# A recommendation tower: the tenth field looked up by one-hots for the sixth pair too, an earlier one-hot, and another output bank and split of transfers at the end

**Profile.** How to read it: one execution, slowest core, us unless ns; L and a number is a source line. 1 busy time by engine, 2 the same in 40 slices (tenths; PEclk the granted TensorE clock), 3 DMA queues, 4 the chain that set the end, 5 groups by cost and what they waited for, 6 DMA issues and landing times.

```text
span 360.8 us, 8580 instructions
## 1 busy us (share of the span) xinstructions
PE 344.9 (96%) x3602; PEld 296.0 (82%) x3602; DVE 248.1 (69%) x256; ACT 178.1 (49%) x355; POOL 256.0 (71%) x278
## 2 busy tenths in 40 slices
PE   6967889999999999999999999999999999999997
PEld 5967788778888788777887888888887888898886
DVE  7899879995769674796757937496757949433120
ACT  1997647334543445333463354543463354554553
POOL 5777777777777777777777777777777777777320
PEclk9999999999999999999999999999999999999999
DMA  5992933432125321343113512144113412242210
GB/s 182 365 343 72 279 99 92 134 84 67 53 75 151 81 55 51 96 134 80 55 53 101 138 55 54 56 131 119 55 53 99 114 51 55 59 112 55 64 25 2
DMA packets 22096, 36.03 MB, mean 100 GB/s; under 512 B 6808, under 2 KB 15210, under 8 KB 22058
## 3 DMA queue, kind: packets, MB, share of 16 engines
q0 software_dynamic: 8704, 17.62, 18.0%
q1 hardware_dynamic: 13354, 17.86, 16.2%
HBM read 32.32 MB, written 0.01 MB: 90 GB/s over the span
## 4 chain that ended last, share of the span: by engine, by line
PE 83%; DVE 7%; issue 5%; DMA 3%; ACT 1%; SPq 1%; DVEq 0%
PE x_bank L723 18%; PE x_bank L728 16%; PE g_bank L771 15%; PE x_bank L802 10%; PE t_bank L743 7%; PE x_bank L817 7%; PE x_bank L790 4%; DMA table_raw<-tbl 3%; DVE onehot L518 3%; DVE table_lo L507 2%; DVE blocks L532 1%; PE t_bank L817 1%; PE g_bank L723 1%; PE g_bank L728 1%; PE x_bank L823 1%
## 5 line engine op out<-in xcount | busy, mean ns | idle before, releaser
L479 POOL DMA_INDIRECT rows<-tbl,index x268 | 253.3, 945 | 83.0 <-issue 79.2
L518 DVE TENSOR_TENSOR onehot<-ids,row_number 128x2048 fp32r<-128x2048 int16 (+3 forms) x85 | 179.5, 2170 | 14.3 <-PE x_bank L728 12.7
L723 PE MATMUL x_bank<-onehot,table_hi 128*128 128x512 f32 (+1 forms) x370 | 87.4, 364 | 6.8 <-DVE onehot L518 2.9
L646 ACT ACTIVATE features<-x_bank 128x512 f32<-128x512 f32 (+1 forms) x43 | 40.1, 932 | 87.0 <-PE x_bank L728 82.2
L728 PE MATMUL x_bank<-onehot,table_lo 128*128 128x512 f32 (+1 forms) x370 | 82.6, 351 | 0.0
L532 DVE COPY blocks<-g_bank 26x208 f32<-26x208 f32 x128 | 46.6, 364 | 50.3 <-PE g_bank L771 41.0
L723 PEld LDWEIGHTS x_bank<-onehot,table_hi 128*128 128x128 f32 x370 | 58.4, 189 | 21.9 <-issue 6.4
L728 PEld LDWEIGHTS x_bank<-onehot,table_lo 128*128 128x128 f32 x370 | 61.4, 189 | 9.8
L771 PEld LDWEIGHTS g_bank<-features 128*58 128x58 f32 x2048 | 57.7, 133 | 9.0 <-issue 4.3
L771 PE MATMUL g_bank<-features 128*58 128x52 f32 x2048 | 61.3, 217 | 2.4 <-ACT features L594 1.5
L606 ACT ACTIVATE blocks<-g_bank 26x208 f32<-26x208 f32 x128 | 43.3, 338 | 23.9 <-PE g_bank L771 21.3
(11 more groups left out here) (50 smaller groups left out, 128.5 us busy)
## 6 DMA issues: line engine op xcount, KB each, us to landing
ids<-ids_onehot SPq DMA_DIRECT2D x36, 128.0 KB, 3.2
rows<-tbl,index POOLq DMA_INDIRECT x268, 3.0
table_raw<-tbl SPq DMA_DIRECT2D x6, 512.0 KB, 12.4
table_raw<-tbl SPq DMA_DIRECT2D x4, 640.0 KB, 11.8
dense_feature<-dense_t SPq DMA_DIRECT2D x8, 128.0 KB, 2.8
dense<-dense_t SPq DMA_DIRECT2D x8, 128.0 KB, 2.5
w1z<-w_pairs SPq DMA_DIRECT2D x1, 768.0 KB, 5.0
z<-blocks SPq DMA_DIRECT2D x7, 78.0 KB
```

The lines of the kernel that those rows point to most:

```text
L479: pool.indirect_dma_start(out=rows[u][:, n, :], out_offset=None, in_=tables[GATHER_FIELDS[n]], in_offset=bass.IndirectOffsetOnAxis(ap=inde ...
L518: dve.tensor_tensor(onehot[c % ONEHOT_SLOTS][0:KROWS, 0:blocks_made * width].rearrange("p (t c) -> p t c", c=width), ids[0:KROWS, col:end_ ...
L646: act.activation(slots[:, at:at + SHIFT * len(pairs) - SHIFT + 1:SHIFT, :], lookup_sums(s, i).rearrange("d (h c) -> d h c", c=PAIR), ACT.C ...
L723: pe.matmul(sums, table_hi[k][0:KROWS, kt, :], onehot_block(c, kt), start=kt == 0, stop=False)
```

**Timings so far.**

- time, median of 3 (lowest to highest): 362.47 us (362.24 to 362.49)
- profiled execution: its own time, span: 362.56 us, 360.8 us
- TensorE matmul / weight load busy: 344.9 / 296.0 us
- VectorE / ScalarE busy: 248.1 / 178.1 us
- GpSimd busy, gathers: 256.0 us, 268
- granted TensorE clock: full in all slices
- chain that ended last: TensorE 83%, VectorE 7%, issue 5%, DMA 3%

**Computes.**

```python
# ids [2048, 26]; tbl_f [1000 to 125000, 128]; r_dense_output [2048, 128]
e = jnp.stack([tbl_f[ids[:, f]] for f in range(26)], axis=1)            # written out in the source
combined = jnp.concatenate([dense_output[:, None, :], e], axis=1)       # 27 features of 128
interactions = jnp.einsum('bfd,bgd->bfg', combined, combined)
iu, ju = jnp.triu_indices(27, k=1)
z = jnp.concatenate([dense_output, interactions[:, iu, ju]], axis=1)
h = jnp.concatenate([z, r_dense_output], axis=1)
h = jnp.maximum(h @ W_top1 + b_top1, 0.0)     # 512
h = jnp.maximum(h @ W_top2 + b_top2, 0.0)     # 256
y = h @ W_top3                                # 1
```

**Patch.** The sixth pair (number 5) joins the pairs whose tenth field is looked up: one more lookup of 256 columns, one gather and one transpose less in each of its two tiles. In the first pair, the one-hot of the fourth table is made before the third table is split, and no longer after it. For the seventh pair the output sums go to another PSUM bank, and the wait for their copy moves from the first layer of the eighth pair's first tile to just before the third layer of that tile. Of the last tile's nine packing transfers GpSimd issues five in place of four, and SyncE four in place of five.

```diff
-EXTRA_PAIRS = (3, 4)
+EXTRA_PAIRS = (3, 4, 5)
...
-POOL_SHIFTS = 4
+POOL_SHIFTS = 5
...
-    [(k, (6, 5)) for k in ODD_FIRST],
+    [(k, (6, 5)) for k in ODD_FIRST] + [(K1H, (5,))],
...
+        def y_sums(s):
+            if s == PAIRS - 2:
+                return t_bank[2][0:1, 0:2, :].rearrange("a f p -> a (f p)")
+            return x_bank[1][0:1, 0:PAIR]
...
             for k in range(K1H):
-                if k >= ONEHOT_SLOTS:
+                if k == ONEHOT_SLOTS - 1:
+                    make_onehot(ONEHOT_SLOTS)
+                elif k > ONEHOT_SLOTS:
                     make_onehot(k)
                 split_table(k)
...
-                act.activation(y_tiles(0, 2), unit_cols(x_bank[1][0:1, 0:PAIR]), ACT.Copy).then_inc(y_copied, 1)
+                act.activation(y_tiles(0, 2), unit_cols(y_sums(s)), ACT.Copy).then_inc(y_copied, 1)
...
-                pe.matmul(x_bank[1][0:1, 0:PAIR], ones[:, :], products[:, :], start=True, stop=True
+                pe.matmul(y_sums(n), ones[:, :], products[:, :], start=True, stop=True
                           ).then_inc(y_summed, 1)
...
                 layer1_dense(PAIRS - 1 + u, 0, u)
-                if u == 0:
-                    pe.wait_ge(y_copied, PAIRS - 1)
                 layer1_dense(PAIRS - 1 + u, 1, u)
                 layer1(PAIRS - 1 + u, range(M1), u)
                 if u == 1:
+                    pe.wait_ge(y_copied, PAIRS - 1)
                     layer3_of_tile(PAIRS - 1, y_bank[0])
```

**Effect.** Run time went up by 0.65%.

The changed kernel took 364.99 us (median of 6, 364.38 to 365.75) against 362.48 us before: ratio 1.0065, 95% interval 1.005 to 1.008. Slower, by 2.5 us, and above the forecast range. Its profiled execution took 364.64 us with a span of 362.7 us.

What follows compares the result with a forecast made beforehand. It took TensorE to set the pace where the change acts and gave the two saved gathers nothing. Lookup +2.2, start -0.9 and end -0.2 us summed to +1.1 us: 363.6 us, between 362.6 and 364.6 us.

Steps and rivals of the forecast that it cites:

- TensorE sets the pace there: Step filling the sixth pair's features: TensorE busy 38.99 of 39.10 us, so work added there lengthens the step.
- The lookup's price, +2.2 us: Sixth pair's filling: ten row blocks, twice multiplied, 1.20 + 1.20 us, less 0.22 us for two transposes: +2.2 us.
- room for the added one-hots: Same step: VectorE, busy 27.89 us, has room for about 2.8 us more of one-hots.
- The start, -0.9 us: First pair: the one-hot ahead of the third table's split partly fills VectorE's 1.36 us idle; 0.9 us passes to TensorE.
- The end, -0.2 us: First layer's second product waits 0.23 us for the copy of the outputs; another bank takes this away: -0.2 us.
- my rival on the other side: Whole kernel: pauseless gathers hold TensorE back; 2.5 us less of them lets start and end pay: 361.4 us; faster 0.08.

**Why the prediction was wrong.**

**The outcome.** The kernel became 2.5 us slower (364.99 against 362.48 us) because of the tenth field's lookup for the sixth pair, which gives TensorE twenty more products (2.38 us) and lets it run into waits for one-hots. With this lookup alone the kernel took 365.47 us against 362.73 us, +2.74 us; with all of the change but this lookup it took 362.42 us, -0.31 us. The direction was forecast, the size (+1.1 us) not. Of the 1.4 us between forecast and outcome, about 0.5 us belong to the lookup (forecast +2.2 us, measured +2.74 us) and 0.8 us to start and end, forecast at -1.1 us together and measured at -0.31 us; nearly all of that is the start.

**TensorE sets the pace there: right.** The lookup adds work to TensorE and takes gathers off GpSimd, and in the middle of the kernel only the first matters. The stretch around the filling grew from 24.62 to 27.66 us with the lookup alone, and later stretches gave back no more than the 0.11 us of the second saved transpose.

**The lookup's price, +2.2 us: too small.** Its twenty products took 2.38 us and each of the two saved transposes gave 0.11 us, one of them in this stretch, as forecast from like rows. Left out was that the fifth lookup shifts the transposes between the lookups: the eight behind the first one went away from there. TensorE then reached the next one-hots before VectorE had them, in batches of 0.98, 1.19 and 1.20 us in place of 0.91 to 0.94 us, together 0.65 us with a gap of 0.04 us; its weight loads waited 1.0 us for one-hots in this filling, and not at all in the kernel before. I had read VectorE's 27.89 us busy of 39.10 as room for the added one-hots; but within the filling VectorE began a one-hot of four blocks of 512 columns each 2.20 us (at 236.19, 238.39 and 240.59 us), and TensorE multiplies four such blocks in 1.83 us (0.92 + 0.91), so that only the transposes in between let VectorE keep up. With the transposes moved forward the stretch shrank by 0.41 us, to 27.22 us, and two of the three slow batches were gone. So the step that failed here is the reading of VectorE's average as room in a burst. What it cost isn't settled to the tenth: 0.65 us by the chain's batches, while with the transposes moved the lookup's whole price in the medians was 1.29 us (363.71 against 362.42 us) in place of 2.74 us. That is less than its products' 2.38 us, and what hid the rest isn't shown.

**The start, -0.9 us: the largest miss.** By making the fourth table's one-hot ahead of the third table's split I wanted to fill idle time of VectorE. I took 0.9 of the 1.36 us that one trace showed and passed all of it to TensorE. In the profiled executions the first feature products did begin 0.99 us earlier, but 0.38 us went in a gap of TensorE's queue among the second tile's transposes, 1.30 in place of 0.92 us. And the 0.99 us was that execution's, not the kernel's: the moved one-hot can't begin before TensorE's first lookup has freed its slot. In three of the five traces with the moved one-hot it waited for that, 0.25 to 1.15 us (the lookup began at 11.80 to 12.65 us there), and it costs the split that it delays 1.2 us. Over the five it began between 14.29 and 15.50 us and the feature products between 39.70 and 40.91 us, where the three traces of the old order had 40.58 to 41.04 us. With the one-hot moved alone the kernel took 362.61 against 362.73 us, ratio 0.9993 (0.9984 to 1.0002). I had the row that shows it, the idle time, but took its length for fixed, and didn't ask what the moved instruction itself waits for. The changed kernel's times spread over 1.4 us, which fits this; that it is the cause of all of the spread isn't shown, as only one of them has a trace.

**The end, -0.2 us: right in kind, its size open.** I had counted the wait that another output bank takes away. From the last tile's feature products on, the changed kernel takes 16.9 us and the old one 17.5 us. The wait taken away was 0.23 us of idle time, but behind it the two products took 0.49 us, where four in one batch now take 0.64 us. Here the wait cost its idle time and the lost overlap, 0.5 us. In the medians little more than the forecast is seen: start and end changed together gave 0.31 us, the start alone 0.12 us. Why the medians show less than the traces isn't shown.

**The gathers: my rival on the other side had a true core.** It said that gathers without a pause hold TensorE back, so that two fewer would pay. They don't hold TensorE in the traces of the kernel before and the changed one, but nearly in the former, which issues 268 without a pause, one each 1.25 us: the last tile's sixteenth was issued at 335.12 us and, by my estimate from the row of its transposes (eight from 337.79 us, 1.04 us long), needed 3.1 us later, while such gathers took 2.77 and 3.37 us to land in two other traces. With 8 of the 32 products taken out that only keep TensorE busy ahead of the first lookup, and the one-hot moved, TensorE was 1.9 us ahead for most of the kernel, waited 2.01 us for the last tile's sixteenth gather, and took 363.64 us against 362.75 us. So two gathers fewer, 2.5 us, move a bound that TensorE would meet only if it were faster, and the price of moving it, 3 us of TensorE, is more than those 2.5 us. By the Trainium skill, page "Perfetto Trace Analysis", section "DMA Instruction — SWDGE (GPSIMD)", such an instruction's slice ends with the making of descriptors and not with the movement; the trace agrees: a slice of 0.94 us, and 2.77 us until it landed.

Summed from the two traces: -0.59 us at the start, +3.01 us in the filling, -0.11 us at this pair's second tile, +0.17 us in the last pair's filling, -0.5 to -0.6 us at the end, is +1.9 us of span. (The two traced executions took 364.64 and 362.56 us, 2.1 us apart, where the medians are 2.5 us apart.) The +0.17 us I can't explain; with the lookup alone it was +0.03 us.

**What to carry to other kernels.**

When two engines run level from end to end, moving work from one to the other pays only by what the receiving one doesn't need; price the move on the engine that is on the path, and ask for a wait on the other before counting its saving. A producer with a low average load can still be the slower one within a burst: compare the rates inside the stretch, and look at what else (here transposes) gave it time. Before passing on an idle gap, ask what the instruction that is moved into it waits for, and look at a second execution.

**What the runs showed of the hardware.**

- TensorE's pace in the first microseconds: 3 to 4 products begun in a microsecond until 7 us in the changed kernel's trace and until 8 us in that with only the moved one-hot, then 5 to 7; single products of 792 ns, median 379 ns. That is about the ratio of TensorE's two levels, 1.2 and 2.4 GHz, but the column of the granted clock reads 1.00 all the while, so that it was the clock isn't shown. TensorE had been idle for 3.1 us ahead. By the Trainium skill, page "TensorE: Matmul & The Clock Gate", Part 1 (The HAM clock gate), the array starts at the lower level, activity releases it, and the moment varies from run to run; the durations agree, the clock column does not show it. Between the traces with the moved one-hot and the same 32 products ahead, the first lookup began at 11.80 to 12.65 us.
- A gap in TensorE's queue that no semaphore explains: 0.92 to 1.30 us among the second tile's transposes, always after ten of them, in all six traces with 32 products ahead of the first lookup. In each of them the trace has recorded 343 products when it begins. With 24 products ahead (16 instructions fewer, as each has its weight load) the new order had a gap of 0.23 us, 8 products further on in the program, among the next lookup's products, and that is again behind 343 products; the old order had none. So in seven traces its place goes by the count of instructions and not by what they do; what it is, and what sets its length, stays open. With 24 products ahead the second tile's products began 1.5 to 1.9 us ahead of the kernel before.
- A stretch in which TensorE is busy for 27.50 of 27.63 us can hold 0.65 us of waiting: a batch that waits between its products' modelled ends shows as a longer batch, not as idle time. The view of the one-hots' line did show it, as 1.0 us that TensorE's weight loads waited.
